# Graph network on one core: the edge-feature products of the dense edge pass on two row halves of the PE array

## The edit

The edge features of a group are loaded twice, into partitions 0 to 63 and 64 to 127. W1's last 64 rows are laid out so that the weights of hidden half 0 lie in partitions 0 to 63 and those of half 1 in partitions 64 to 127. The two 64-row products of a group no longer stand each behind its half's 128-row products, but next to each other behind all four, the first on the lower rows of the array, the second on the upper. Both still accumulate in psH[0] and psH[1] as before.

```diff
-        W1e = sb("W1e", [DE, HID])
+        W1e = sb("W1e", [P, P])
...
-                ef = [sb(f"ef{q}", [DE, 4 * P]) for q in range(4)]
+                ef = [sb(f"ef{q}", [P, 4 * P]) for q in range(4)]
...
-                        sp.dma_start(W1e[:, :], W1[2 * D:2 * D + DE]).then_inc(m_w, 16)
+                        for c in range(2):
+                            sp.dma_start(W1e[c * DE:(c + 1) * DE, :], W1[2 * D:2 * D + DE, c * P:(c + 1) * P]).then_inc(m_w, 16)
...
-                                sp.dma_start(ef[q][:, :], edge_t[:, bass.ds(4 * P * g, 4 * P)]).then_inc(m_ef[q], 16)
+                                for c in range(2):
+                                    sp.dma_start(ef[q][c * DE:(c + 1) * DE, :], edge_t[:, bass.ds(4 * P * g, 4 * P)]).then_inc(m_ef[q], 16)
...
-                                pe.wait_ge(m_ef[g1 % 4], 16 * (g1 // 4 + 1))
+                                pe.wait_ge(m_ef[g1 % 4], 32 * (g1 // 4 + 1))
                                 for c in range(2):
                                     hid = slice(c * P, (c + 1) * P)
                                     past(pe, m_gelu, 2 * (g1 - 1) + (c + 1))
                                     nc.tensor.matmul(psH[c][:, :], W1s[:, 0, hid], gT[g1 % 4][:, 0, :], start=True, stop=False)
                                     nc.tensor.matmul(psH[c][:, :], W1s[:, 1, hid], gT[g1 % 4][:, 1, :], start=False, stop=False)
-                                    nc.tensor.matmul(psH[c][:, :], W1e[:, hid], ef[g1 % 4][:, :], start=False, stop=True).then_inc(m_hid, 1)
+                                for c in range(2):
+                                    half_rows = slice(c * DE, (c + 1) * DE)
+                                    nc.tensor.matmul(psH[c][:, :], W1e[half_rows, :], ef[g1 % 4][half_rows, :], start=False, stop=True).then_inc(m_hid, 1)
```

More of the change, by code:

```diff
@@ L1525, in _ @@
                             sp.sem_inc(passed, 1)
-                        sp.wait_ge(m_w, 176)
+                        sp.wait_ge(m_w, 192)
                         for q in range(4):
@@ L1544, in _ @@
                     def _(pe):
-                        pe.wait_ge(m_w, 176)
+                        pe.wait_ge(m_w, 192)
                         for step in range(NQ + 2):
@@ L1580, in _ @@
                         act.wait_ge(m_zero, 1)
-                        act.wait_ge(m_w, 176)
+                        act.wait_ge(m_w, 192)
                         def emit(i, q, live):
@@ L1601, in _ @@
                     def _(dve):
-                        dve.wait_ge(m_w, 176)
+                        dve.wait_ge(m_w, 192)
                         def emit(i, q, live):
```

## What the kernel has to compute

```python
# h: (50000, 128) nodes; edge_features: (50000, 64); HID = 256
msg_in = jnp.concatenate([h[src], h[dst], edge_features], axis=-1)      # 128 + 128 + 64
m = gelu(msg_in @ W1 + b1) @ W2 + b2                                    # W1: (320, 256), W2: (256, 128)
agg = segment_sum(m, dst) / maximum(count(dst), 1)
upd = gelu(concatenate([h, agg]) @ U1 + b3) @ U2 + b4
out = x + layernorm(upd + h) * gamma + beta
```

## Baseline

| what | value |
|---|---|
| time, median of 3 | 3070.36 us (3067.91 to 3070.39) |
| time of the profiled execution | 3068.22 us |
| its span in the profile | 3066.5 us |
| TensorE matmul busy, whole span | 2560.5 us (84%) |
| GpSimd busy, whole span | 1571.4 us (51%) |
| VectorE, ScalarE busy, whole span | 1640.8 us (54%), 1130.3 us (37%) |
| mean granted TensorE clock | 0.88 of full speed |
| dense edge pass: first gather, last edge-feature product | 1359.6 us, 2216.4 us |

### One profiled run, no edit

One profiled execution on the slowest core, in us unless ns is written; L12 is line 12 of the kernel. 1 busy time (PEld: TensorE's weight loads), 2 busy tenths in 40 slices (PEclk: granted clock), 3 DMA queues, 4 the chain that ended last, 5 costly groups with the idle time before them and its releaser, 6 DMA issues. The chain is left out here.

```text
span 3066.5 us, 59306 instructions
## 1 busy us (share of the span) xinstructions
PE 2560.5 (84%) x13912; PEld 1852.5 (60%) x13912; DVE 1640.8 (54%) x6065; ACT 1130.3 (37%) x2563; POOL 1571.4 (51%) x1602
## 2 busy tenths in 40 slices
PE   1178888887548888859999999999955799999997
PEld 1066666677438888855555555555544577777775
DVE  5466666744656666642222222222255488888886
ACT  0077777730004555542222222222200255555554
POOL 0377777720003522137777777777300266666666
PEclk6588898875559999989999999999955899999998
DMA  9277777753449999974444444444344666666664
GB/s 345 80 200 207 212 208 206 207 152 109 138 129 295 340 322 319 317 242 118 130 130 130 130 130 126 128 126 127 92 136 138 175 198 199 201 199 199 202 200 136
DMA packets 687620, 565.44 MB, mean 184 GB/s; under 512 B 67695, under 2 KB 561625, under 8 KB 687508
## 3 DMA queue, kind: packets, MB, share of 16 engines
q1 hardware_dynamic: 548468, 360.14, 40.2%
q0 software_dynamic: 46016, 103.71, 12.8%
q10 hardware_dynamic: 93024, 100.18, 9.5%
HBM read 359.72 MB, written 204.03 MB: 184 GB/s over the span
## 5 line engine op out<-in xcount | busy, mean ns | idle before, releaser
L1539 POOL DMA_INDIRECT got<-part,idx_h x643 | 610.4, 949 | 213.8 <-issue 186.7
L804 POOL DMA_INDIRECT xx<-in_x,idx_t x392 | 376.4, 960 | 139.7 <-issue 116.4
L1616 DVE TENSOR_TENSOR mb<-psM,b2B 128x512 f32<-128x512 f32 x98 | 67.8, 692 | 623.8 <-PE psM L1574 623.8
L1369 POOL DMA_INDIRECT dst<-part,idx_h x141 | 133.6, 948 | 471.0 <-ACT ho L1404 431.0
L1596 ACT ACTIVATE G<-psH,b1c 128x512 f32<-128x512 f32 x196 | 134.7, 687 | 479.0 <-PE psH L1568 479.0
L832 ACT ACTIVATE hh<-xx,nmr,rstd 128x128 f32<-128x128 f32 x784 | 311.0, 479 | 0.3 <-issue 0.2
L1216 PE MATMUL psAf<-ohf,rowsf 128*128 128x128 f32 x704 | 178.0, 435 | 155.9 <-DMA rowsf<-m_rows 75.8
L1771 ACT ACTIVATE z<-v,nmr,rstd 128x128 f32<-128x128 f32 x392 | 161.5, 482 | 283.8 <-DVE nmr L1798 283.8
L1216 PEld LDWEIGHTS psAf<-ohf,rowsf 128*128 128x128 f32 x704 | 154.9, 325 | 178.9 <-issue 122.1
L865 DVE BATCH_NORM_STATS2 stat<-xx 128x6 f32<-128x128 f32 x784 | 160.2, 277 | 165.4 <-issue 110.3
L1700 POOL TENSOR_TENSOR h<-hb,b4B 128x512 f32<-128x512 f32 x98 | 123.4, 1259 | 220.8 <-issue 218.5
(11 more groups left out here) (273 smaller groups left out, 5270.0 us busy)
## 6 DMA issues: line engine op xcount, KB each, us to landing
pt<-part SPq DMA_DIRECT2D x196, 256.0 KB
part<-ztile SPq DMA_DIRECT2D x7, 3584.0 KB
xx<-in_x SPq DMA_DIRECT2D x98, 256.0 KB
db<-local_rows SPq DMA_DIRECT2D x98, 256.0 KB
h_rows<-hh SPq DMA_DIRECT2D x98, 256.0 KB, 2.8
rows<-h_rows SPq DMA_DIRECT2D x392, 64.0 KB
x<-in_x SPq DMA_DIRECT2D x98, 256.0 KB
x1b<-xo ACTq DMA_DIRECT2D x98, 256.0 KB
```

What stands on the lines that cost most here:

```text
L804: nc.gpsimd.indirect_dma_start(out=xx[g % 8][:, 4 + j, :], out_offset=None, in_=x[:, :], in_offset=bass.IndirectOffsetOnAxis(ap=idx_t[:, g ...
L1539: nc.gpsimd.indirect_dma_start(out=got[g % 4][:, c, j, :], out_offset=None, in_=h1[:, :], in_offset=bass.IndirectOffsetOnAxis(ap=idx_h[:, ...
```

## Forecast, written ahead of the run

With TensorE cut from 8.57 to about 7.7 us a group, GpSimd's gathers at 8.20 us were to bound the dense edge pass. It would end near 2182 in place of 2222 us, 40 us saved: 3030 us, range 3018 to 3056.

## Measured

The edit saved 0.76% of the run time.

The changed kernel took 3047.33 us (median of 4, 3045.59 to 3050.02) against 3070.38 us of the kernel before: ratio 0.9924, 95% interval 0.9908 to 0.9940, a gain of 23 us. The forecast was 3030 us (3018 to 3056), a gain of 40 us.

A forecast was written before the change was run, and what follows sets the result against it.

The forecast's parts named there:

- TensorE sets the pace before, the gathers are close behind: Dense edge pass before the change: TensorE takes 8.57 us a group, the gathers 8.20 us; GpSimd waited only 27.1 us.
- The visit to 64 rows: Six products of a group: going to 64 rows and back costs an extra 0.1 to 0.2 us, twice a group.
- The two products overlap by half: 64-row pair: second call's first pass runs beside first call's second pass, about 1.3 us in place of 2.1.
- The gathers run at 1.25 us and end 20 us earlier: GpSimd's queue: without waits the last gather starts at about 2162 us, where it started at 2182.6.
- TensorE ends about 20 us after the last gather: End of dense edge pass: 3 us landing, then some 17 us of TensorE work, ending near 2182, before near 2222.
- The second load is hidden: Edge-feature loads: the second load, 128 KB a group, is hidden at a DMA share of 0.45.
- If the halves don't overlap at all, 30 us remain: 64-row pair: without any overlap, the saved switch still gives about 0.3 us a group, 30 us.
- The clock falls with TensorE's new waits: TensorE waiting for gathers: ten groups at half clock cost about 80 us against 40 saved, 3110 us; slower 0.06.
- the sum of 40 us: Dense edge pass: gathers end some 20 us earlier, TensorE is less behind them, ending near 2182, not 2222.

## Afterwards

### Why the prediction was right about the new bound and short of the size

The main cause of the measured outcome: the dense edge pass was bound by TensorE at 8.57 us a group and is now bound by GpSimd's indirect gathers, 643 of them one after another, 1.25 us from start to start, or 8.20 us a group. Of the 1.2 us a group that the change frees on TensorE, only about 0.4 us can be used before the gathers bound the pass. In the changed kernel the gathers are also held up more than before, by 18.7 us in all in place of 3.6 us, since 88 of them start while VectorE multiplies two operands from SBUF. With that multiply reading PSUM instead (and the bias b2 left out of the messages), the time fell by about 42 us (ratio 0.9864) in place of 23 us (0.9924).

- **TensorE sets the pace before, the gathers are close behind.** Right. From 1600 to 1700 us TensorE was busy 100% of the time before and 91% after, waiting for gathers.
- **The visit to 64 rows costs 0.1 to 0.2 us more a call, and one of two visits is saved, about 0.3 us a group.** Right in kind, a little low. With the order alone changed the six products took 5.44 us in place of 5.84 us, 0.40 us saved. The forecast counted the slower product ahead of the 64-row one and the slower 64-row product; it missed that the 128-row product behind them is slower as well, 0.96 us (2008.61 to 2009.57) in place of 0.86 us. "Mode switching requires drain" (the Trainium skill, TensorEngine Tiling (Array Packing), Key Properties) agrees with this: a 128-row product takes 0.86 us where another 128-row one follows and 0.95 us where a 64-row one does.
- **The two products overlap by half, 1.3 us for the pair, as passes issue in order.** Wrong, and without weight in the time. The pair took 1.06 us with the two row halves and 1.91 us on the same one. Both products ran together throughout: two of the four matmul instructions start within 0.01 us of each other, the other two 0.53 us later. The same page and section says that different tiles can execute weight loads and matmuls in parallel, and the trace agrees. As both values lie below the gathers' 8.20 us a group, the error moved nothing.
- **The gathers run at 1.25 us and end 20 us earlier.** This is the term of the sum that was mis-sized. The forecast took 642 x 1.25 = 802 us from the first gather to the last; it was 820.1 us. The pace itself held (1.25 us from start to start); what the sum put at nothing was that a gather can be held up. In the kernel before only 18 gathers met the multiply, 3.6 us. Up to 1800 us groups of 8.57 us drifted against the gathers' 1.25 us, and 16 of them met; from 1800 to 2145 us every multiply began 0.01 to 0.26 us after a gather had started, and none was met. Once TensorE waits for each group's gathers, its transposes, its W2 products and then VectorE's multiply follow at a fixed distance from a gather, and 88 of the pass's 98 multiplies met one gather's start each. Between 1564 and 1798 us the long gathers stand mostly 7.7 and 8.9 us apart in turn, one to a group. That the fixed distance comes from these waits is argued from this spacing; no run varied it. With the multiply reading PSUM, the gathers spanned 803.1 us, as the sum had it.
- **TensorE ends about 20 us after the last gather.** Right: the last gather started at 2176.3 us and the last W2 products ended at 2195.7 us (2191.86 + 3.84), 19.4 us. Before the change it was 38.2 us, so this half of the forecast gain, 20 us, came in nearly whole (19 us). Of the other half, the 20 us by which the gathers were to end earlier, 3 us came.
- **The second load is hidden.** Right: added alone to the kernel before, it gave a ratio of 0.9996 (0.9986 to 1.0006).
- **If the halves don't overlap at all, 30 us remain.** The number was met (with the order alone the ratio was 0.9904, about 29 us), but partly by luck: the sum was 0.3 us of TensorE's time for each of the 98 groups. TensorE was freed of 0.40 us, which is 39 us, the gathers bound the pass there too, and 47 of them met the multiply, 7.1 us.
- **The clock falls with TensorE's new waits (the way to a slower end).** Did not happen. The granted clock was 1.00 from 1400 to 2100 us with TensorE busy 90 to 92%.

So the sum of 40 us was that of a pass whose gathers run free, and the missing 17 us are, within 2 us, the 18.7 us of held-up gathers. The Trainium skill (SBUF — State Buffer, Who interferes with whom) says that "a DVE instruction with two SBUF inputs contends with a GpSimd instruction that reads SBUF", and one with at most one SBUF input, outside the 2-port modes, does not. The traces here agree in both directions: of 88 gathers that start inside the two-input multiply 80 took over 1.0 us, and of 76 inside the same multiply with one operand in PSUM none did (longest 0.957 us). The same section reports a probe in which `tensor_tensor` did not stall a DMA; here, with both inputs in SBUF, it did hold up indirect gathers, by up to 0.50 us each, and the measurement decides. That the gather's reading of its row numbers from SBUF is what meets the multiply is my reading; no run here varied it.

### What to carry to other kernels

When a change takes the lead from one engine, price the next engine as it will run then: first how much of the freed time it can use at all (here 0.4 of 1.2 us a group), and then whether its new rhythm ties its instructions to another engine's that shares something with it. An engine that waits for a producer every round puts whatever follows it in a fixed phase to that producer, so a collision that was rare by drift can become one a round. The fixed phase can also be a harmless one, as it was in the second half of the kernel before. Look for a few long instructions among hundreds of equal ones, and for what ran when they started, before the change is made: here the view of the gathers before had a median of 944 ns and a longest of 1463 ns.

Of a change with two parts, ask which part the new bound lets count. Here the order of the products alone gave as much as the order with the second load and the row halves.

### What the runs showed of the hardware

- Two 64-row float32 products of 512 columns, on rows 0 to 63 and 64 to 127 and into different PSUM tensors, took 1.06 us together; on the same rows, 1.91 us. Each product is two matmul instructions, written one product after the other in the program, and I had expected the second product to start beside the first one's second pass. In the trace of the kernel after two of the four start within 0.01 us of each other, and the other two together 0.53 us later.
- One visit to 64-row products between 128-row ones (float32, 512 columns) cost about 0.4 us beyond the 0.86 us a product takes otherwise: 0.09 us on the product ahead (0.95 us), 0.19 us on the last 64-row product (1.05 us) and 0.10 us on the first product behind (0.96 us). Two 64-row products on the same rows next to each other pay it once.
- An indirect gather issued by GpSimd that starts during a VectorE tensor_tensor with both inputs in SBUF takes longer by what is left of that instruction less 0.12 us (88 starts, 18.7 us). One that starts before the multiply is not lengthened (67 multiplies began during a gather, the longest of these took 0.947 us). With one input in PSUM there is no such effect (76 starts, 0.2 us in all).
